# A four-layer attention and expert kernel: logits in strips, lists by quarters, another order of self attention, and returns inside the attention rounds

### Which function is being tuned?

```python
# layer 0, feed-forward: top 2 of 8 experts, each with a capacity
logits = xt @ gate_w                      # (2048, 8)
top_logits, top_idx = jax.lax.top_k(logits, k)
...
exp_rank = jnp.cumsum(exp_mask.reshape(k * n, E), axis=0) - 1
exp_mask = exp_mask * (exp_rank < cap)
...
# layer 1, feed-forward: self attention of 16 heads of 8, then top 2 of 8 experts
attn_w = jax.nn.softmax(jnp.einsum('bhqd,bhkd->bhqk', q, k) / jnp.sqrt(HD), axis=-1)
attn_out = (attn_w @ v) @ Wo + bo
out1 = _layernorm(x + attn_out, ln1_g, ln1_b)
top_g, top_i = jax.lax.top_k(jax.nn.softmax(out1 @ Wr, axis=-1), 2)
acc = sum over e of gate_e * (gelu(out1 @ We1[e] + be1[e]) @ We2[e] + be2[e])
return _layernorm(out1 + acc, ln2_g, ln2_b)
# layer 2: cross attention, then experts that choose their tokens (gate_w again gives 2048 x 8 logits)
```

### What does the change do?

The routing logits are computed with the gate as the stationary operand, padded to 32 columns: four matmuls of 512 tokens each write four strips of 32 partitions of one bank; a copy, four transposes and a second copy bring them into the old layout. The prefix matmuls of the first pick are issued when that pick is made, write the layout of the scan, and include the token itself with a negative sign, so that a copy and a subtraction go. The block tables are made in quarters, each beside its quarter of the lanes. The weights of the wide attention (2048 KB) are requested behind the results of block 2 rather than ahead of block 0. In self attention the natural scores, projections and weighted values are interleaved in another order, the query split is made a round earlier, and the scale and affine steps of the norm move from DVE to ACT and POOL. `NormPhase` goes; `ReturnNorm` does its work inside the rounds of the layer 2 attention, which begin at round -4 instead of -3. The returned rows of layer 1 get buffers of their own.

```diff
             def dve_prepare(self, v):
+                self.dve_prepare_keys(v)
+                self.dve_prepare_values(v)
...
                     if has(-3):
+                        if self.ahead is not None:
+                            self.ahead.dve_apply(v, i + 3)
                         self.pre.dve_stats(v, i + 3)
+                    if self.ahead is not None:
+                        if i == -4:
+                            self.dve_prepare_keys(v)
+                        if has(-4):
+                            self.ahead.dve_stats(v, i + 4)
+                        if i == -4:
+                            self.dve_prepare_values(v)
...
             def pe_logits(self, p):
                 p.wait_ge(ln_xT_done, self.before.t0 + B)
-                for t_ in range(NT):
-                    ins = p.matmul(ps[:, 0, E * t_:E * t_ + E], xnT[:, 128 * t_:128 * t_ + 128], K(f"gate{self.L}"), start=True, stop=True)
+                for j in range(4):
+                    ins = p.matmul(ps[32 * j:32 * j + 32, 0, :], K(f"gate{self.L}"), xnT[:, 512 * j:512 * j + 512], start=True, stop=True)
                 ins.then_inc(self.s.logits, 1)
+                p.wait_ge(self.s.chain, self.strips_at)
+                for c in range(4):
+                    ins = p.transpose(ps[:, 3, 128 * c:128 * c + 128], logit_strips[:, 128 * c:128 * c + 128], ident)
+                ins.then_inc(self.s.logits, 1)
+
+            def dve_strips(self, v):
+
+                v.wait_ge(self.s.logits, 2 * self.L + 1)
+                self.strips_at = self.link(v.tensor_copy(logit_strips, ps[:, 0, :]))
+                v.wait_ge(self.s.logits, 2 * self.L + 2)
+                v.wait_ge(self.s.chain, self.link(v.tensor_copy(
+                    rt["val"][:, :, :].rearrange("p (j c) e -> p j c e", j=4),
+                    ps[:, 3, :].rearrange("p (c j n) -> p j c n", c=4, j=4)[:, :, :, 0:E])))
...
             def pe_prefix(self, p):
                 s = self.s
-                p.wait_ge(s.picked, 2 * self.L + 2)
                 for k, sel in enumerate(("sel1", "sel2")):
-                    p.matmul(ps[:, 1, 128 * k:128 * k + 128], K("before"), rt[sel][:, :, :].rearrange("p t e -> p (t e)"), start=True, stop=True)
-                    ins = p.matmul(ps[:, 2, 128 * k:128 * k + 128], K("all_ones"), rt[sel][:, :, :].rearrange("p t e -> p (t e)"), start=True, stop=True)
+                    p.wait_ge(s.picked, 2 * self.L + 1 + k)
+                    picks = rt[sel][:, :, :].rearrange("p t e -> p e t")
+                    to = lambda bank: ps[:, bank, 0:256].rearrange("p (e k t) -> p e k t", e=E, k=2)[:, :, k, :]
+                    p.matmul(to(1), K("not_after"), picks, start=True, stop=True)
+                    ins = p.matmul(to(2), K("all_ones"), picks, start=True, stop=True)
                 ins.then_inc(s.prefix, 1)
...
-                after(v.tensor_copy(e_kt(tot[:, :]), e_first(ps[:, 2, 0:256])))
-                after(v.tensor_tensor_scan(scan[:, :], K("segment"), tot[:, :], 0.0, ALU.mult, ALU.add))
+                after(v.tensor_tensor_scan(scan, K("segment"), ps[:, 2, 0:256], 0.0, ALU.mult, ALU.add))
...
-                after(v.tensor_tensor(scan[:, :], scan[:, :], tot[:, :], ALU.subtract))
-                after(v.tensor_tensor(e_kt(scan[:, :]), e_kt(scan[:, :]), e_first(ps[:, 1, 0:256]), ALU.add))
+                after(v.tensor_tensor(scan, scan, ps[:, 1, 0:256], ALU.add))
...
-                blocks = of_block[:, 0:2 * NT * self.n].rearrange("p (x b) -> p x b", b=self.n)
-                after(v.tensor_tensor(blocks, pos_hi.unsqueeze(2).to_broadcast([128, 2 * NT, self.n]),
-                                      K("iota")[:, 0:self.n].bitcast(I32).unsqueeze(1).to_broadcast([128, 2 * NT, self.n]), ALU.is_equal))
-                v.tensor_tensor(block_token[:, 0:2 * NT * self.n].rearrange("p (k t b) -> p k t b", k=2, t=NT),
-                                blocks.rearrange("p (k t) b -> p k t b", k=2),
-                                K("token_id").unsqueeze(1).unsqueeze(3).to_broadcast([128, 2, NT, self.n]), ALU.mult)
                 for q in range(4):
-                    at = 8 * q
+                    at, n = 8 * q, self.n
+                    blocks = of_block[:, n * at:n * at + 8 * n].rearrange("p (x b) -> p x b", b=n)
+                    after(v.tensor_tensor(blocks, pos_hi[:, at:at + 8].unsqueeze(2).to_broadcast([128, 8, n]),
+                                          K("iota")[:, 0:n].bitcast(I32).unsqueeze(1).to_broadcast([128, 8, n]), ALU.is_equal))
+                    v.tensor_tensor(block_token[:, n * at:n * at + 8 * n].rearrange("p (x b) -> p x b", b=n), blocks,
+                                    K("token_id")[:, at % NT:at % NT + 8].unsqueeze(2).to_broadcast([128, 8, n]), ALU.mult)
                     v.tensor_tensor(lane[:, at:at + 8, :], pos_lo[:, at:at + 8].unsqueeze(2).to_broadcast([128, 8, 128]),
                                     K("iota").bitcast(I32).unsqueeze(1).to_broadcast([128, 8, 128]), ALU.is_equal).then_inc(self.s.lanes_done, 1)
...
-            def sync(self, sp):
+            def sync(self, sp, beside=None):
                 s, per = self.s, CAP0 // 128
                 results = self.results.rearrange("(b p) n -> p b n", p=128)
                 for b in range(self.n):
                     sp.wait_ge(s.y_done, self.n0 + b + 1)
                     sp.dma_start(results[:, b, :], tok_y[:, b % 4, :]).then_inc(s.y_out[b % 4], 16)
+                    if beside is not None and b == 1:
+                        beside(sp)
...
+        class ReturnNorm:
+
+
+
+            def __init__(self, experts):
+                self.x, self.rstd_done = experts, sem("return_rstd_done")
+                self.stats_at = {}
+
+            def dve_stats(self, v, b):
+                for t_ in (2 * b, 2 * b + 1):
+                    self.x.dve_back(v, t_)
+                made = [marked(v.bn_stats(inner_stats[:, 2 * b + k, :], res[:, 2 * b + k, :])) for k in range(2)]
+                for k in range(2):
+                    v.wait_ge(chain, made[k])
+                    ins = v.bn_aggr(inner_mv[:, 2 * b + k, :], inner_stats[:, 2 * b + k, :])
+                self.stats_at[b] = marked(ins)
+
+            def pool_rstd(self, g, b):
+                tiles = inner_rstd[:, 2 * b:2 * b + 2]
+                g.wait_ge(chain, self.stats_at[b])
+                g.tensor_scalar(tiles, inner_mv[:, 2 * b:2 * b + 2, 1], 1e-6, None, ALU.add).then_inc(self.rstd_done, 1)
+                g.wait_ge(self.rstd_done, 2 * b + 1)
+                g.tensor_tensor(tiles, tiles, K("minus_half"), ALU.pow).then_inc(self.rstd_done, 1)
+                if 2 * b + 4 < NT:
+                    self.x.pool_back(g, 2 * b + 4, 2 * b + 6)
+
+            def dve_apply(self, v, b):
+                v.wait_ge(self.rstd_done, 2 * b + 2)
+                for k in range(2):
+                    ins = v.scalar_tensor_tensor(return_xs[:, k, :], res[:, 2 * b + k, :], inner_mv[:, 2 * b + k, 0:1],
+                                                 inner_rstd[:, 2 * b + k:2 * b + k + 1].to_broadcast([128, D]), ALU.subtract, ALU.mult)
+                linked(v, ins)
+                w, c = (K(n).unsqueeze(1).to_broadcast([128, 2, D]) for n in ("ln2_g", "ln2_b"))
+                linked(v, v.tensor_tensor(return_xs, return_xs, w, ALU.mult))
+                linked(v, v.tensor_tensor(return_xs, return_xs, c, ALU.add))
+                tiles = x[:, 2 * b:2 * b + 2, :]
+                linked(v, v.tensor_tensor(tiles, tiles, return_xs, ALU.add))
...
                         if g == 1 and is_in(o):
...
-                        if g in (3, 5, 7) and is_in(b):
-                            pv(b, (g - 3) // 2)
-                        if g == 3 and is_in(o):
...
-                        if g >= 4 and is_in(n):
-                            natural(n, g - 4)
-                        if g >= 4 and is_in(i):
-                            if g == 4:
-                                wait(p, ln_x_done, self.ln.r0 + o + 1 if is_in(o) else 0)
-                                wait(p, ln_xT_done, self.ln.t0 + i - 3 if is_in(i - 4) else 0)
-                            project(i, g - 4)
-                    for g in range(4, NG):
-                        if is_in(n):
-                            natural(n, g)
+                            back(o, i, is_in)
+                        if g == 3:
+                            if is_in(n):
+                                natural(n, 0)
+                            if is_in(o):
+                                heads(o, i, is_in)
+                            if is_in(b):
+                                pv(b, 0)
+                            if is_in(o):
+                                out(o)
+                            if is_in(n):
+                                natural(n, 1)
                         if g == 4 and is_in(i):
-                            project(i, 4)
```

(142 more changed lines are left out.)

133 lines of the change are left out of this document (21 added, 112 removed).

### What did one profiled run look like?

How to read it: one execution, slowest core, us unless ns; L and a number is a source line. 1 busy time by engine, 2 the same in 40 slices (tenths; PEclk the granted TensorE clock), 3 DMA queues, 4 the chain that set the end, 5 groups by cost and what they waited for, 6 DMA issues and landing times.

```text
span 1259.2 us, 17556 instructions
## 1 busy us (share of the span) xinstructions
PE 904.2 (72%) x5815; PEld 707.1 (56%) x5815; DVE 689.7 (55%) x1540; ACT 500.4 (40%) x1052; POOL 507.6 (40%) x600
## 2 busy tenths in 40 slices
PE   4897399986896699999874899205983146458885
PEld 2776299653665466666553899104763035346673
DVE  2673524476774656666736344365764831356652
ACT  2573055573343244444330355003762112335543
POOL 3362155484453333323300453763433427444520
PEclk8897599998998788888875799655995559869998
DMA  5000434210000000000004222110003203400001
GB/s 202 2 14 22 162 104 105 52 43 15 1 2 23 0 1 5 5 5 5 5 10 155 47 64 58 36 33 1 2 1 119 86 18 73 84 1 1 1 1 34
DMA packets 42663, 50.28 MB, mean 40 GB/s; under 512 B 8000, under 2 KB 35776, under 8 KB 42192
## 3 DMA queue, kind: packets, MB, share of 16 engines
q1 hardware_dynamic: 35152, 37.55, 9.2%
q0 software_dynamic: 7424, 11.61, 4.5%
HBM read 36.40 MB, written 12.75 MB: 39 GB/s over the span
## 4 chain that ended last, share of the span: by engine, by line
PE 53%; DVE 20%; issue 10%; POOL 6%; ACT 6%; DMA 4%; POOLq 0%; DVEq 0%; SPq 0%; ACTq 0%
PE ps L1138 6%; PE ps L1151 6%; PE ps L632 4%; PE ps L1985 3%; PE ps L1974 3%; PE ps L1988 3%; PE ps L2002 2%; PE ps L2018 2%; DVE nmax L2168 2%; PE ps L620 2%; PE ps L674 2%; PE ps L876 2%; PE ps L676 2%; PE ps L697 2%; DVE nmax L759 1%
## 5 line engine op out<-in xcount | busy, mean ns | idle before, releaser
L1176 ACT ACTIVATE big<-ps,big 128x128 f32<-128x128 f32 x320 | 91.2, 368 | 121.4 <-PE ps L1138 121.4
L1092 POOL DMA_INDIRECT kblk<-rows,idx x80 | 81.9, 1024 | 140.8 <-PE ps L1122 71.7
L2184 POOL TENSOR_TENSOR keys_r<-big,cw 128x1024 fp32r<-128x1024 f32 x32 | 62.0, 1941 | 128.8 <-PE ps L1988 115.6
L2168 DVE TENSOR_REDUCE nmax<-ps 128x2 f32<-128x512 f32 x128 | 82.6, 684 | 44.6 <-PE ps L1974 43.0
L1138 PE MATMUL ps<-kblk,big 128*128 128x128 f32 x640 | 90.9, 287 | 3.0 <-DVE kblk L1185 1.9
L350 POOL TENSOR_SCALAR rstd<-mv 128x2 f32<-128x2 f32 x56 | 12.8, 228 | 191.5 <-DVE mv L345 190.3
L1151 PE MATMUL ps<-big 128*128 128x128 f32 (+1 forms) x640 | 86.8, 279 | 0.8 <-DVE kblk L1221 0.4
L1138 PEld LDWEIGHTS ps<-kblk,big 128*128 128x128 f32 x640 | 80.8, 198 | 6.1 <-issue 4.4
L2083 ACT ACTIVATE big<-ps 128x1024 f32<-128x1024 f32 x64 | 64.8, 1025 | 38.9 <-PE ps L1988 38.9
L470 PE MATMUL ps<-cw,kT 128*128 128x128 f32 x48 | 11.7, 333 | 94.6 <-ACT kT L463 88.7
L1151 PEld LDWEIGHTS ps<-big 128*128 128x128 f32 x640 | 78.5, 193 | 1.4 <-issue 0.6
(11 more groups left out here) (324 smaller groups left out, 2378.9 us busy)
## 6 DMA issues: line engine op xcount, KB each, us to landing
big<-in_experts SPq DMA_DIRECT2D x24, 578.0 KB, 5.8
results<-kblk SPq DMA_DIRECT2D x80, 64.0 KB
big<-in_xw SPq DMA_DIRECT2D x3, 704.0 KB, 4.3
cw<-in_cols SPq DMA_DIRECT2D x1, 2107.0 KB, 13.8
pT<-in_wide_w SPq DMA_DIRECT2D x1, 2048.0 KB
kblk<-rows,idx POOLq DMA_INDIRECT x80
x<-in_x SPq DMA_DIRECT2D x1, 1024.0 KB, 8.0
choice_sums_odd<-xn SPq DMA_DIRECT2D x1, 1024.0 KB, 15.3
```

Of the source, the lines that this page charges most:

```text
L1092: g.indirect_dma_start(tok_x[:, b % 4, :], None, self.rows, bass.IndirectOffsetOnAxis(ap=idx[:, b:b + 1], axis=0), bounds_check=N - 1, oob ...
L1176: ins = a.activation(tok_h[:, b % 2, c, :], ps[:, 2 + b % 2, 128 * c:128 * c + 128], self.gelu, bias=self.slot(b).bias1[:, c:c + 1])
L2168: v.tensor_reduce(nmax[:, n % 2, k, 2 * g:2 * g + 2], ps[:, k, :].rearrange("p (h k) -> p h k", h=2), X_AXIS, ALU.max, negate=True).then_i ...
```

### How long did it take before?

| what | value |
|---|---|
| time, median of 3 runs | 1260.26 us (1258.83 to 1260.33) |
| profiled execution: own time, span | 1260.98 us, 1259.2 us |
| busy share PE, DVE, POOL, ACT | 72%, 55%, 40%, 40% |
| chain that ended last | PE 53%, DVE 20%, issue 10%, POOL 6%, ACT 6%, DMA 4% |
| routing of layer 0: first logit matmul to first expert matmul | 119.03 to 157.70 us |
| self attention: transposes of the maxima of two batches running | 606.99 and 634.89 us |
| routing of layer 1: first logit matmul to first expert matmul | 663.63 to 701.11 us |
| last expert matmul of layer 1 done | about 787 us |
| attention of layer 2: splits of two rounds running (L765) | 883.59 and 892.48 us |
| third routing: last logit matmuls to their first reader | 959.94 to 961.26 us |

### Faster or slower?

Change in run time: -3.0%.

The changed kernel takes 1220.88 us (median of 4 runs, 1218.27 to 1225.47), against 1260.3 us before: a ratio of 0.970, 95% interval 0.968 to 0.972. It is faster by some 39 us, where 61 were forecast, and lies above the range of 1183 to 1217 us.

What follows compares the result with a forecast made beforehand. The prediction held that no engine is full where the change acts, serial chains setting the time, with self attention limited to its PE gap. Sum: 1260 - 29 (returns) - 20 (routing) - 12 (self attention) = 1199 us, range 1183 to 1217.

Steps and rivals of the forecast that it cites:

- layer 2's first split comes 40 us earlier: Between layer 1's last expert and layer 2's first split: in rounds the split needs four batches, near 825 instead of 864.90.
- A batch was put at 7.5 us: In the returns ahead of layer 2's first split: estimated time per batch, which put that split near 825.
- four or five rounds of layer 2's attention carry 2.5 us more each, and 11 us go back: Layer 2's attention rounds carry the remaining returns: some 2.5 us more each on DVE and POOL, leaving net 29 us.
- the new order of self attention fills only the gap beside 25.20 us of PE work, 1.5 us a round, 12 us: Self attention: a round has 25.20 us of PE work in 28; only that gap fills, over eight rounds.
- The slower norm at the end: End of self attention: the norm gets slower on ACT and POOL, to be taken off the 12 us; no size given.
- routing loses 20 us: Routing is one serial chain, so what it loses counts in full: together 20 us.
- logits: Routing logits take about 3.8 us instead of 6.98: 3.2 saved in each of three routings, near 10.
- prefix and two dropped steps: Routing: the earlier prefix and two dropped DVE steps give some 2 us in each of two routings, 4.
- lists by quarters: Routing's block tables by quarters: list matmuls start 2 us earlier but then wait for DVE, so 1.5 each, 3.
- the first gather: Layer 0: without the wide weights ahead, it lands after about 3 us instead of 6.75, so 3.5 saved.

### Why was the prediction wrong?

**The main cause of the measured time.** The changed kernel took 1220.9 us, 39 us less than before where 61 were forecast. It is faster because serial stretches got shorter: the new order of self attention (20 us of the profile; with the old order put back the kernel took 1236.9 us), the routing (17 us, of which 3.6 go back in the experts of layer 0), and, by only 6 to 10 us, the returns in the attention rounds of layer 2 (with the returns back in a phase of their own the kernel took 1226.9 us). It is slower than forecast because those rounds gave back 27.8 us of the 33.5 us by which layer 2 starts earlier. Of the 27.8 us, 18.8 arose behind the first round, and 13.0 of these went when DVE's returned work for four batches was left out (the kernel then took 1205.6 us). The other 9.0 arose in the first round, where PE waited 9.85 us for a key table that stood in POOL's queue. What is left behind the first round, 5.8 us, is open.

**Forecast: layer 2's first split comes 40 us earlier.** The mechanism was right, the size was 33.5 us: the split came 45.1 us behind the last expert matmul instead of 78.5. The forecast left 35.5 us from the first gather to the split (75.5 less 40); it was 42.1. The trace shows 6.4 us of that at the start, ahead of the first batch. The first gather behind the norm of batch 0 starts 20.7 us behind the very first (755.11 and 775.79), where it was 14.2 before (789.38 and 803.63), since DVE now prepares the keys of layer 2 ahead of the first returned rows, and for this waits until POOL has issued eight gathers and cleared `big`:

```profile
768.16 0.32 DVE L574 MEMSET big<- 64x64 f32 x2 [15.44 <-POOL big L598]
768.51 1.28 DVE L578 TENSOR_SCALAR big<-big,cw 128x2048 int32<-128x2048 int32 x1
769.83 2.35 DVE L580 SCALAR_TENSOR_TENSOR big<-big,cw 128x2048 f32<-128x2048 f32 x1
772.22 1.51 DVE L1258 SCALAR_TENSOR_TENSOR kblk<-kblk,rc_p 128x128 f32<-128x128 f32 x4
```

Before, the first returned rows were summed 4.8 us behind the first gather (794.20), and this preparation came after the returns. No run moved it alone. A batch was put at 7.5 us and took 8.2 and 8.3: gathers start at 775.79, 783.95 and 792.29 us. POOL issues four gathers and takes six small steps for each batch, one after the other, and is hardly idle in between.

**Forecast: four or five rounds of layer 2's attention carry 2.5 us more each, and 11 us go back.** This step failed. Seven rounds took 92.6 us instead of 64.8. Three things were left out of the 2.5 us:

- The work itself is larger. One round's share, by the fourth round's instructions: the norm, its affine step and the addition 849.65 to 851.61 us, the sum of the returned rows and the statistics 852.52 to 854.74, so 4.2 us.
- Most of it did not hide in DVE's idle time. In the changed kernel PE waited 14.5 us for the maxima, which DVE takes behind this work; before it was 2.1. With the work moved ahead of the output, the kernel took 1223.4 us, no less: the wait moved to the projections, which write the PSUM bank that DVE then read later. Left out, it made the seven rounds 12.0 us shorter and the kernel 15 us faster, of 16.8 us by the plain sum of four batches.
- POOL was not counted as a queue. The first round's key table took 1.92 us but stood behind four gathers for a batch that DVE took up only in the next round. With the table ahead of the gathers the kernel took 1214.6 us instead of 1220.9, and the first round 14.3 us instead of 18.9. Of the other 4.4 us that this round lost the trace shows 4.25 as a wait of PE for the table, which now stood behind six small steps on POOL; no run moved these.

What of the 27.8 us belongs to PE's lower clock was not isolated. For about the same matmuls PE was busy for 62.6 us after and 58.1 before, at a mean granted clock of 0.80 and 0.90, so 4.5 us longer; with DVE's work left out it was busy for 56.7 us at 0.87. The Trainium skill, "TensorE: Matmul & The Clock Gate", "What's actually happening", has the array at either 1.2 or 2.4 GHz by how busy it has been. The trace agrees: the same eight matmuls of the natural scores take 2.04 us in the first round, at a granted clock of 0.50 behind a wait of 12.9 us, and 1.19 us in each later one, at 1.00.

**Forecast: the new order of self attention fills only the gap beside 25.20 us of PE work, 1.5 us a round, 12 us.** The direction was right, the bound was not. It took PE's busy time as a floor. From the first to the eighth transposes of the maxima, PE was busy for 180.71 us of 200.63 at a mean granted clock of 0.87, and after the change for 164.95 us of 182.37 at 0.97. So of 18.3 us, 15.8 are shorter busy time for the same batches, and only 2.5 are less idle time. In that stretch the clock stood at its lower level (0.50) for 53.4 us before and for 10.2 after; with the old order alone put back it was 53.4 again, and PE was busy for 180.6 us. That the order raises the clock is thereby shown. Why it does is not: PE's waits there added up to 19.2 us before and 17.7 after, but the longest was 1.6 us before and 0.9 after. The stretch ahead of these rounds gained another 2.7 us. The slower norm at the end cost little: from the last transposes of the maxima to the logits it is 29.3 us, before 28.7.

**Forecast: routing loses 20 us.** Near. Layer 0 gained 9.7 us up to the first expert matmul, with the terms close: logits 3.1 (3.2 forecast), prefix and two dropped steps 1.7 (2), lists by quarters 0.9 (1.5), the first gather 4.0 (3.5). Layer 1 gained 5.5, the third routing and all behind it 1.9. What was missed is where the 2048 KB of wide weights went: one gather took 7.44 us behind them, and the experts of layer 0 took 83.8 us instead of 80.2. With the request ahead of the first gather, that first gather took 6.88 us and the experts 81.7. So some 1 to 2.7 of these 4 us were a collision put off, not avoided. The total of that run, 1225.6 us (1220.4 to 1228.0), is not clear of the changed kernel's.

### What carries over to other kernels?

Work moved off a serial stretch into a pipelined loop costs there what the in-order engines of the loop must carry: write down each engine's list for one round, in order, and ask which consumer stands next behind the new items, on every engine that gets some. Where moving the items along the list only moved the wait, as here, less work on that engine was what made the kernel faster; handing the work to another engine was not tried. Where one urgent item stands behind issues that nobody needs yet, a swap gives back what those issues cost (4.6 us here). And PE's busy time at a mean granted clock below 1 is no floor: another order of the same matmuls raised the clock from 0.87 to 0.97 and took 15.8 us off the busy time itself.

### What did the runs show of the hardware?

- Two DVE instructions took several times their length beside one of POOL. Two `SCALAR_TENSOR_TENSOR` of 128x128 elements (L1596) took 2.27 us where they began at 818.07 us, inside POOL's key table (L822, 817.73 us, 2.21 us), and 0.58 us in the round that began at 841.6. The Trainium skill, "SBUF — State Buffer", "Who interferes with whom", says that a DVE instruction with two SBUF inputs contends with a GpSimd instruction that reads SBUF. The trace agrees, with a DVE end some 0.4 us behind that of POOL. In the timeline of the kernel after:

```profile
817.73 2.21 POOL L822 TENSOR_TENSOR keys_r<-big,cw 128x1024 fp32r<-128x1024 f32 x1
818.07 2.27 DVE L1596 SCALAR_TENSOR_TENSOR kblk<-kblk,inner_mv,inner_rstd 128x128 f32<-128x128 f32 x2
...
849.65 0.58 DVE L1596 SCALAR_TENSOR_TENSOR kblk<-kblk,inner_mv,inner_rstd 128x128 f32<-128x128 f32 x2
```

- A gather landed later where the 2048 KB of wide weights had been requested ahead of it: 6.75 us (before), 6.88 (the request put back) and 7.44 (a later gather of the changed kernel), against 2.78 us for the first gather of the changed kernel.
- Issuing a gather kept POOL busy for 1.0 to 1.2 us, with 0.3 us between two: four of them held its queue from 801.92 to 807.29 us.
- The order of PE's work in self attention set its granted clock: 0.87 with the old order, in two kernels, and 0.97 with the new one, with PE idle for 19.9 and 17.4 us.
